# Four normalised convolutions of sixteen images on one core: three engines' image loops written out

## The edit

Four loops on engines become Python loops, so that their bodies stand once for each turn in the engine's program, with constants in place of registers: SyncE's and ScalarE's loops over images 1 to 13, VectorE's loop over images 0 to 14, and VectorE's loop of six turns in `statistics`. GpSimd's loop over images, and the loops on the engines that prepare the first image, stay as they are.

```diff
@@ SyncE
             image(0, False, True, True)
-            with sp.Fori(1, B - 2) as b:
+            for b in range(1, B - 2):
                 image(b, True, True, True)
             image(B - 2, True, True, False)
@@ ScalarE
             conv5(0, False, True, True)
-            with act.Fori(1, B - 2) as b:
+            for b in range(1, B - 2):
                 take_x3(b, True, True)
                 conv5(b, True, True, True)
@@ VectorE, in statistics
                 if with_next:
                     wave_part(b + 1, 0)
-                with dve.Fori(0, EARLY // PER3) as i:
+                for i in range(EARLY // PER3):
                     for u in range(PER3):
                         g = i * PER3 + u
                         take(g, records_early[:, bass.ds(g, 1), :].rearrange("p n t -> p (n t)"))
@@ VectorE
             first_image(STEPS // PER - 1, True)
-            with dve.Fori(0, B - 1) as b:
+            for b in range(B - 1):
                 statistics(b, True)
                 conv5(b, True)
             statistics(B - 1, False)
```

## The computation

```python
x = x + _L0_conv_ref(_gn(x), L0_conv_weights_real, L0_conv_weights_imag)
x = x + _L1_conv_ref(_gn(x), L1_conv_coeff_real, L1_conv_coeff_imag, L1_conv_proj)
x = x + _L2_conv_ref(_gn(x), L2_conv_W, L2_conv_b)
x = x + _L3_conv_ref(x, L3_conv_weight)
```

## Baseline

| | before |
|---|---|
| median of 3 executions | 4782.51 us (4780.56 to 4785.73) |
| profiled execution, its time | 4782.43 us |
| profiled execution, its span | 4780.6 us |
| instructions in the trace | 211698 |
| TensorE busy, matmul | 4500.5 us, 94% |
| VectorE busy | 2903.9 us, 61% |
| ScalarE busy | 3035.9 us, 64% |
| mean granted TensorE clock | 0.939 of full |
| code brought by the two instruction queues | 10.81 MB and 1.79 MB |

### Its profile

The page is one execution under the profiler, slowest core; times in us unless marked ns, Lnnn a source line. Parts: engine busy times, 40 slices in busy tenths (PEclk is TensorE's granted clock), DMA queues, the critical chain, the costliest instruction groups (busy, mean ns, idle before and its releaser), DMA issues.

```text
span 4780.6 us, 211698 instructions
## 1 busy us (share of the span) xinstructions
PE 4500.5 (94%) x89932; PEld 3976.3 (83%) x89932; DVE 2903.9 (61%) x5021; ACT 3035.9 (64%) x5094; POOL 511.2 (11%) x840
## 2 busy tenths in 40 slices
PE   7888583799999999999999999999999999999999
PEld 6888461679898889898889888888888888888877
DVE  7888696565656565656565656555555555565531
ACT  7888463456666666666666666666666666666655
POOL 5555240000000000000000000000000000000000
PEclk8887655799999999999999999999999999999999
DMA  9888214132323232323223232323232323231312
GB/s 294 269 270 275 74 44 120 41 81 60 86 65 85 66 78 73 78 74 77 75 71 81 69 82 69 83 65 87 60 91 60 91 56 96 51 100 47 91 29 55
DMA packets 509855, 444.48 MB, mean 93 GB/s; under 512 B 104304, under 2 KB 506480, under 8 KB 508912
## 3 DMA queue, kind: packets, MB, share of 16 engines
q1 hardware_dynamic: 508976, 431.87, 32.9%
HBM read 289.11 MB, written 142.61 MB: 90 GB/s over the span
## 4 chain that ended last, share of the span: by engine, by line
PE 81%; DVE 1%; SPq 0%; issue 0%; DMA 0%; ACT 0%; DVEq 0%; ACTq 0%
PE bank L1193 77%; PE bank L1174 3%; PE bank L1163 1%; DVE x L1597 1%; DVE n L1607 0%; SPq L142 0%; SPq L1078 0%; DMA x<-x_in 0%; SPq L133 0%; PE bank L1254 0%; PE bank L1261 0%; ACT x L1492 0%; DMA spec_parts<-spectrum_dram 0%; ACT x L1478 0%; ACT x L1460 0%
## 5 line engine op out<-in xcount | busy, mean ns | idle before, releaser
L1193 PE MATMUL bank<-x,w 64*64 64x512 f16 x40320 | 2553.2, 378 | 1.5 <-ACT x L1478 1.3
L1193 PEld LDWEIGHTS bank<-x,w 64*64 64x64 f16 x40320 | 1870.4, 105 | 250.6 <-issue 26.8
L1597 DVE TENSOR_TENSOR x<-bank,x 64x256 f32<-64x256 f32 x2048 | 865.5, 423 | 745.6 <-PE bank L1174 712.0
L1492 ACT ACTIVATE x<-bank,const 64x256 f32<-64x256 f32 x1792 | 887.4, 495 | 622.8 <-PE bank L1193 604.5
L1193 PE MATMUL bank<-n,w 64*64 64x387 f16 x24768 | 1212.9, 326 | 0.5 <-ACT x L1460 0.5
L1193 PEld LDWEIGHTS bank<-n,w 64*64 64x64 f16 x24768 | 1037.3, 105 | 84.7 <-issue 2.6
L1174 PE MATMUL bank<-waves_sb,wave 64*64 64x256 f16 x7680 | 1107.5, 268 | 0.0
L1174 PEld LDWEIGHTS bank<-waves_sb,wave 64*64 64x64 f16 x7680 | 808.5, 190 | 22.0 <-issue 0.4
L1621 DVE BATCH_NORM_STATS2 records_early<-x x576 | 312.4, 555 | 518.9 <-ACT x L1466 322.5
L1442 ACT ACTIVATE n<-x,rstd_b 128x512 f16<-128x512 f32 (+1 forms) x512 | 369.9, 723 | 335.6 <-DVE x L1597 335.6
L1693 DVE SCALAR_TENSOR_TENSOR x<-x,rstd 128x520 f16<-128x520 f32 (+1 forms) x464 | 345.9, 749 | 178.9 <-ACT x L1478 167.2
(11 more groups left out here) (166 smaller groups left out, 3183.3 us busy)
## 6 DMA issues: line engine op xcount, KB each, us to landing
x_chunk<-x_in SPq DMA_DIRECT2D x128, 1024.0 KB, 7.7
x<-x_in SPq DMA_DIRECT2D x1024, 128.0 KB, 2.6
y_out<-x SPq DMA_DIRECT2D x1024, 128.0 KB, 2.2
spec_parts<-spectrum_dram SPq DMA_DIRECT2D x256, 32.0 KB
coeff<-coeff_r_in SPq DMA_DIRECT2D x8, 512.0 KB, 3.6
coeff<-coeff_i_in SPq DMA_DIRECT2D x8, 512.0 KB, 4.6
spectrum_dram<-spec SPq DMA_DIRECT2D x16, 256.0 KB, 3.3
spectrum_dram<-diagonal SPq DMA_DIRECT2D x16, 256.0 KB, 3.5
```

The lines of the kernel that those rows point to most:

```text
L1193: return nc.tensor.matmul(out[halves(j), 0:rows * width], w[halves(r), wh, a, b, halves(j ^ (s & 1))], src[halves(r), row + a:row + a + ro ...
L1492: last = nc.scalar.activation(place[HALF * h:HALF * (h + 1), 2 * (s % 2):2 * (s % 2) + 2, xi:W:2], src[out_of, h], ACT.Identity, bias=cons ...
L1597: last = nc.vector.tensor_tensor(x2[u % 2][HALF * xi:HALF * (xi + 1), h:ROWS:2, :], bank[4 + u % 2][half, :].rearrange("p (j w) -> p j w", ...
```

## Forecast, written ahead of the run

TensorE was taken to bound the two-convolution stage, its idle time capping any gain. From 4782.5 us, 1 us for VectorE's inner loop and 1 us for everything else came off: about 4780 us, range 4766 to 4795.

## On the chip

New time over old: 0.9984, so close to no change.

The kernel after takes 4774.90 us (median of 16 executions, 4773.37 to 4779.60), the kernel before 4782.44 us beside it: 7.5 us less, ratio 0.9984 with a 95% interval of 0.9977 to 0.9991. That is inside the predicted band of 0.2%, and clear of the noise.

A forecast was written before the change was run, and what follows sets the result against it.

The forecast's parts named there:

- the predicted band of 0.2%: Whole kernel: time within 0.2% of the kernel before, given chance 0.80, against 0.11 faster and 0.09 slower.
- the limit given for it: TensorE's idle time caps its gain: 6.5 us first image, 0.3 us a looped stretch, 6.6 us around the last.
- The term that the loops were credited with, 2 us: Whole change: 1 us for VectorE's inner loop in the last image plus 1 us for everything else.
- TensorE bounds the stage, so little can be gained: Two-convolution stage of sixteen images: TensorE busy 239.67 of 240 us, ScalarE 153.75, VectorE 140.72.
- ScalarE loses nothing visible to its loop: Square root opening the second convolution: idle ahead 4.70 us looped, 4.68 us in the last image, both ended by VectorE's variance.
- TensorE can gain at most its idle time, 0.3 us in a stretch of looped images: TensorE between 1440 and 1680 us: only idle time is gainable; the larger first and last stretches are start and drain.
- 1 us for VectorE's inner loop: VectorE's six-turn statistics loop, in the last image: 1 us credited; elsewhere its chain is covered by other TensorE work.
- 1 us for everything else: All the rest of the change beyond VectorE's inner loop in the last image: 1 us credited.
- Slower, if fetching code stops an engine once in each image for as long as a transfer, which four result banks should hide: ScalarE or VectorE stops 2.6 us per image, TensorE feeling all: 15 x 2.6 = 39 us, 4821 us; slower chance 0.09.

## Review

### Why the prediction was right, and where it was too small

The prediction put the change inside 0.2% of the time of before, at about 4780 us; measured were 4774.9 us against 4782.4 us, 0.16% less. The time lies in the range and the band held, but not by the limit given for it: TensorE's idle time in the looped images was to bound the gain, and the gain went past it. That it stayed under the band's 9.6 us is in part luck. The term that the loops were credited with, 2 us, is 7.5 us.

The main cause of the measured outcome is the turn of ScalarE's image loop, 4.6 us of the 7.5. The branch back to the next image stops ScalarE's sequencer for 2.5 to 3.2 us until its code has come, just ahead of its first move of a 3x3 bank, and for 0.84 to 1.49 us of that ScalarE stands idle, the rest being hidden behind work already handed to it. TensorE, which waits for that bank, then starts its products late: summed over the looped turns it loses 3.4 us there before, and nothing after. With ScalarE's loop alone written out the kernel took 4.6 us less; with the loop kept but its turn moved to where ScalarE waits 4.7 us for VectorE anyway, 3.7 us less, and in both TensorE's loss there is gone. About 0.85 us of ScalarE's idle time does not reach TensorE: at an idle time of 0.83 us TensorE's starts lie 0.16 us apart, at 1.49 us 0.65 us, at 1.87 us 1.01 us, where 0.13 us is usual. The 3x3 steps take seven result banks in turn, which fits such a cover; no run changed their number. Most of the rest is SyncE's by the medians: its loop written out took 3.9 us off alone, and 8.2 us together with ScalarE's.

Point by point:

- *TensorE bounds the stage, so little can be gained.* Right in the main: a stop of 2.5 to 3.2 us in every looped image cost TensorE a fraction of a microsecond each.
- *ScalarE loses nothing visible to its loop.* This step failed. It compared the idle time ahead of the square root in a looped image and in the last one, 4.70 and 4.68 us. The square root stands in the middle of the loop's body; the turn stands ahead of the first 3x3 move, where a looped image shows 1.49 us and image 14, outside the loop, 0.04 us.
- *TensorE can gain at most its idle time, 0.3 us in a stretch of looped images.* Wrong as a bound. The modelled ends of matmuls cover gaps: 0.65 us between two starts was shown as 0.33 us of idle time, and one of 0.17 us as none. The time between starts would have shown them. The Trainium skill states in "Perfetto Trace Analysis", in the summary of the profiler window per engine type, that for TensorE the profiler reports an estimated end. This trace agrees, with those 0.65 and 0.33 us.
- *1 us for VectorE's inner loop.* Not shown: both of VectorE's loops written out alone took 1.0 us off, with an interval that holds zero; on top of ScalarE's 1.4 us, and on top of ScalarE's and SyncE's nothing (0.6 us more), all within the noise. Its long branch lies where VectorE waits for ScalarE in any case, and its inner one takes 0.09 to 0.15 us.
- *1 us for everything else.* This is the mis-sized term: ScalarE's turn, 3.7 to 4.6 us, and SyncE's loop, 3.9 us alone, were in it.
- *Slower, if fetching code stops an engine once in each image for as long as a transfer, which four result banks should hide.* The stop exists and was priced about right (2.6 us said, 2.4 to 3.5 us measured), and work in hand and banks hid most of it, not all: TensorE lost 3.4 us over the looped turns. But it belongs to the kernel before: it comes with the branch back, not with written-out code, which fetched 0.82 MB through its queue where the loops fetched 1.79 MB. The Trainium skill has the rule in "Runtime: NRT & Kernel Launch", under "Instruction fetch mechanics": a taken branch whose target lies outside the pages at hand forces a DMA fetch before the engine goes on, while straight code is fetched ahead. The trace agrees with both halves: 2.5 to 3.2 us at ScalarE's far branch, with one code packet behind each, and no stop at the same place in the written-out program.

How SyncE comes in is shown in part. Written out, its transfers start 488 ns after one another in place of 522 ns (medians), fewer of them are under way as ScalarE's branch runs (3.0 on the mean, 3.3 to 3.7 in four executions with SyncE's registers), ScalarE's mean idle time was 0.92 us in place of 1.04 to 1.30 us, and TensorE's loss behind the first 3x3 move was 2.1 us in place of 3.4 to 6.1 us. That fits most of the 3.9 us of SyncE alone; that the register work ahead of each transfer is what delays the transfers is argued from a kernel with SyncE's turns halved and its registers kept, which gained nothing (0.1 us), and not shown. It cannot explain the 3.6 us that SyncE adds by the medians once ScalarE's stop is gone: those stay open. The traces do not settle them, because an undisturbed image took about 242.03 us in five of the ten profiled executions (one of each kernel) and about 241.85 us in the other five, and thirteen images at one level or the other differ by 2.3 us. The execution with ScalarE's loop written out was at the upper level, the one with ScalarE's and SyncE's at the lower.

### What to carry to other kernels

Look at what stands right behind a long loop's branch back on each engine: here the stop was a wait for code, and it cost only what the buffers ahead of the bounding engine did not cover. Turning the loop by part of its body, so that the branch falls into a wait that is there anyway, bought nearly as much on ScalarE as writing it out (3.7 against 4.6 us). When matmuls fill a profile, compare starts, not idle times, and compare a looped image with one outside the loop at the turn itself.

### What the runs showed of the hardware

- A branch back over a long body took 2.4 to 3.5 us on ScalarE, 2.7 to 3.5 us on VectorE and 2.5 to 2.9 us on SyncE to the next instruction; VectorE's and GpSimd's short inner loops took 0.09 to 0.15 us and at most 0.11 us a turn.
- Behind every one of ScalarE's taken branches back (60, and 11 with the turn moved) one 8192 B code packet started 0.86 to 1.44 us later; behind the loop's exit there was none.
- ScalarE's stop was longer with more data transfers under way as its branch ran: 2.62 us on the mean with three, 3.04 us with four. With the turn moved none was under way, and it took 2.4 to 2.8 us.
- The loops, with their register instructions, fetched more code than the same work written out: 1.79 MB against 0.82 MB in queue 14.
- Undisturbed images came at two levels, 242.03 and 241.85 us, at the full granted clock, one in each execution. The level does not follow the work: the kernel before and the one with GpSimd's inner loop written out, equal in time, had 242.04 and 241.84 us in image 14, and the kernel after had the upper one in its profiled execution, its slowest. The difference grows over the 3x3 products; what selects the level was not found.
